# Transposing the quantised hidden rows by DMA after a second rounding pass on GpSimd

**Profiler page.** One profiled execution on the slowest core, in us unless ns is written; L12 is line 12 of the kernel. 1 busy time (PEld: TensorE's weight loads), 2 busy tenths in 40 slices (PEclk: granted clock), 3 DMA queues, 4 the chain that ended last, 5 costly groups with the idle time before them and its releaser, 6 DMA issues.

```text
span 167.0 us, 3705 instructions
## 1 busy us (share of the span) xinstructions
PE 141.1 (85%) x1044; PEld 112.5 (67%) x1044; DVE 141.1 (85%) x392; ACT 129.4 (77%) x403; POOL 85.6 (51%) x123
## 2 busy tenths in 40 slices
PE   5995969979999999579978994489899999999651
PEld 5984849949999999479867862256555665555530
DVE  0459999988899889987999999987999999999921
ACT  3068598598999999677897966837999999999730
POOL 6050543937788999999684716421342222332220
PEclk9999999999999999999999999959999999999999
DMA  4999997000000000000000000000101011010111
GB/s 125 330 386 386 370 365 270 2 4 0 0 0 2 4 0 0 2 0 0 0 2 4 0 0 0 0 2 0 63 4 63 11 52 63 0 63 0 65 63 63
DMA packets 8334, 11.53 MB, mean 69 GB/s; under 512 B 577, under 2 KB 6914, under 8 KB 8322
## 3 DMA queue, kind: packets, MB, share of 16 engines
q1 hardware_dynamic: 8114, 11.28, 19.8%
q10 hardware_dynamic: 208, 0.12, 0.3%
HBM read 9.29 MB, written 2.10 MB: 68 GB/s over the span
## 4 chain that ended last, share of the span: by engine, by line
PE 26%; DVE 25%; ACT 19%; POOL 17%; issue 10%; ACTq 1%; POOLq 0%; DVEq 0%
ACT g_relu L455 8%; PE bank L858 7%; PE bank L886 6%; ACT hq_t L467 6%; POOL probs L294 4%; PE bank L828 3%; DVE h_amax L731 3%; POOL xt_lo L311 3%; POOL w_sb L331 3%; ACT xq_t L474 3%; DVE neg_max L549 2%; PE bank L906 2%; DVE h_sb L726 2%; PE bank L984 2%; PE bank L871 2%
## 5 line engine op out<-in xcount | busy, mean ns | idle before, releaser
L403 ACT ACTIVATE expd<-bank,exp_bias,rstd 128x77 f32<-128x77 f32 x128 | 51.2, 435 | 2.1 <-DVE exp_bias L559 2.1
L964 PE MATMUL bank<-w_q,xq_t 128*128 128x512 bf16 x128 | 33.7, 388 | 7.6 <-DVE h_sb L726 7.4
L340 POOL TENSOR_SCALAR h_rounded<-h_sb,h_mul 128x1024 f32<-128x1024 f32 x16 | 18.0, 1126 | 40.4 <-DVE h_mul L744 40.4
L403 ACT ACTIVATION_READ_ACCUMULATOR expd<-bank,exp_bias,rstd 128x1 f32 x128 | 28.8, 225 | 0.0
L455 ACT ACTIVATE g_relu<-bank 128x512 f32<-128x512 f32 x32 | 19.0, 593 | 7.1 <-PE bank L964 7.0
L964 PEld LDWEIGHTS bank<-w_q,xq_t 128*128 128x128 bf16 x128 | 10.4, 98 | 20.5 <-DVE h_sb L726 8.6
L294 POOL TENSOR_TENSOR probs<-expd,inv_sum 128x512 f32<-128x512 f32 x16 | 16.8, 1052 | 13.1 <-DVE inv_sum L564 11.6
L726 DVE TENSOR_TENSOR h_sb<-bank,g_sq 128x512 f32<-128x512 f32 x32 | 21.9, 685 | 1.3 <-ACT g_sq L461 1.3
L886 PE MATMUL bank<-bw_hi,pt_hi 128*128 128x256 f32 x80 | 20.4, 290 | 2.9 <-DVE x_sb L584 1.8
L461 ACT ACTIVATE g_sq<-g_relu 128x512 f32<-128x512 f32 x32 | 20.2, 631 | 1.0
L392 ACT ACTIVATE pt_hi<-bank 128x384 fp32r<-128x384 f32 (+1 forms) x32 | 12.2, 435 | 10.6 <-PE bank L871 10.4
(11 more groups left out here) (96 smaller groups left out, 306.4 us busy)
## 6 DMA issues: line engine op xcount, KB each, us to landing
xt_sb<-x_t SPq DMA_DIRECT2D x4, 512.0 KB, 10.2
x_sb<-x SPq DMA_DIRECT2D x8, 256.0 KB, 9.4
out<-x_sb SPq DMA_DIRECT2D x16, 128.0 KB, 1.9
w_sb<-wg_t SPq DMA_DIRECT2D x1, 1024.0 KB, 9.0
w_sb<-wu_t SPq DMA_DIRECT2D x1, 1024.0 KB, 12.1
w_sb<-wd_t SPq DMA_DIRECT2D x1, 1024.0 KB, 14.4
wq_sb<-wq_t SPq DMA_DIRECT2D x1, 512.0 KB, 5.4
wo_sb<-wo SPq DMA_DIRECT2D x1, 512.0 KB
```

Of the source, the lines that this page charges most:

```text
L340: pool.tensor_scalar(h_rounded[:, u, :], h_sb[:, u, :], h_mul[:, u:u + 1], MAGIC, ALU.mult, ALU.add).then_inc(hr_done, 1)
L403: last = act.activation(expd[:, u, h * CTX:(h + 1) * CTX], ps[:, col:col + CTX], ACT.Exp, bias=exp_bias[:, u, h:h + 1], scale=rstd[:, bass ...
L964: last = pe.matmul(bank[2 * f + m][:, :], xq_t[:, u, k, :], w_q[:, 2 * m + k, f * HF:(f + 1) * HF], start=(k == 0), stop=(k == KD - 1))
```

**Starting point.**

| what | value |
|---|---|
| median of the runs | 170.72 us |
| the profiled execution: own time / span | 168.9 us / 167.0 us |
| busy over the span: PE, DVE, ACT, POOL | 141.1, 141.1, 129.4, 85.6 us |
| busy from 125 to 135 us: PE, DVE, ACT, POOL | 9.43, 9.57, 9.81, 2.56 us |
| granted PE clock: 105 to 115 us / 115 to 167 us | 0.83 / 1.00 |
| chain that ended last, by engine | PE 26%, DVE 25%, ACT 19%, POOL 17%, issue 10% |

**Task.**

```python
def act_quant(x):
    scale = 127.0 / jnp.clip(jnp.max(jnp.abs(x), axis=-1, keepdims=True), EPS, None)
    return jnp.clip(jnp.round(x * scale), -128.0, 127.0) / scale
def weight_quant(w):
    scale = 1.0 / jnp.clip(jnp.mean(jnp.abs(w)), EPS, None)
    return jnp.clip(jnp.round(w * scale), -1.0, 1.0) / scale
def bitlinear(x, w):
    return act_quant(x) @ weight_quant(w).T
def ffn(x, w_gate, w_up, w_down):
    g = bitlinear(x, w_gate)
    u = bitlinear(x, w_up)
    h = jnp.square(jax.nn.relu(g)) * u
    return bitlinear(h, w_down)
x = x + cross_attention(layernorm(x), ctx)
x = x + ffn(layernorm(x), w_gate, w_up, w_down)
```

**Patch.** GpSimd rounds h in two passes: the first as before, the second subtracts the constant and writes the integers as bf16 to h_q. A DMA issued by SP transposes h_q into one of four slots of hq_t, which lies in the space of the gate weights' f32 copy. The down product of a tile is made two steps behind, alternately in two banks, and DVE adds it three steps behind. The rounding of x moves from DVE to GpSimd from tile 2 on. The last tile (15) keeps the path over PE and ACT. The stores are issued by SP between the transposes.

```diff
         h_rounded = sb("h_rounded", [P, 2, FF])
-        hq_t = sb("hq_t", [P, 2, KF, P], BF16)
+        h_q = sb("h_q", [P, 2, FF], BF16)
         PT_CUT = (slice(0, 3), slice(3, PT))
-        ht_ps = [bank[4 + u][:, :].bitcast(F16) for u in range(2)]
+        ht_ps = bank[5][:, :].bitcast(F16)
         xq_ps = bank[6][:, 0:P].bitcast(F16)
+        down_ps = (bank[7][:, 0:D], bank[4][:, 0:D])
+        hq_t = w_sb[:, 0:2, :].rearrange("p c n -> p (c n)").bitcast(BF16).rearrange(
+            "p (s k q) -> p s k q", s=SLOTS, k=KF)
...
         yunit_done = sem("yunit_done")
-        hr_done, ht_done, ht_copied = sem("hr_done"), sem("ht_done"), sem("ht_copied")
+        hr_done, hq_done = sem("hr_done"), sem("hq_done")
+        ht_in = [sem(f"ht_in{u}") for u in range(2)]
+        ht_done, ht_copied = sem("ht_done"), sem("ht_copied")
         down_done, y_done, stored = sem("down_done"), sem("y_done"), sem("stored")
...
-            with sp.Fori(0, PER_BATCH) as i:
-                sp.wait_ge(y_done, i * B + B)
-                for b in range(B):
-                    sp.dma_start(out_view[:, bass.ds(i, 1), b, :],
-                                 x_sb[:, bass.ds(i * B + b, 1), :]).then_inc(stored, 16)
+            def transpose_h(t, n):
+                sp.wait_ge(hq_done, t + 1)
+                if after(t, SLOTS):
+                    sp.wait_ge(down_done, t - SLOTS + 1)
+                sp.dma_start_transpose(hq_t[:, n, :, :], h_q[:, n % 2, :]).then_inc(ht_in[n % 2], 16)
+            def store(t):
+                sp.wait_ge(y_done, t + 1)
+                sp.dma_start(out_view[:, t // B, t % B, :], x_sb[:, t, :]).then_inc(stored, 16)
+            for t in range(TILES + 2):
+                if t < TILES - 1:
+                    transpose_h(t, t % SLOTS)
+                if t >= 2:
+                    store(t - 2)
             sp.wait_ge(stored, 16 * TILES)
...
                 if after(t, 2):
-                    pool.wait_ge(ht_done, t - 1)
+                    pool.wait_ge(hq_done, t - 1)
                 pool.sem_inc(pool_waited, 1)
                                    ALU.add).then_inc(hr_done, 1)
+            def narrow_h(t, u, pair):
+                pool.wait_ge(hr_done, t + 1)
+                if after(t, 2):
+                    pool.wait_ge(ht_in[u], pair * 16)
+                pool.tensor_scalar(h_q[:, u, :], h_rounded[:, u, :], 1.0, -MAGIC, ALU.mult,
+                                   ALU.add).then_inc(hq_done, 1)
+            def round_x(t, u):
+                one = bass.ds(t, 1)
+                pool.wait_ge(xqt_done, t - 1)
+                pool.tensor_scalar(x_rounded[:, u, :].unsqueeze(1), xc_sb[:, one, :], x_mul[:, one], MAGIC, ALU.mult,
+                                   ALU.add).then_inc(xr_done, 1)
...
                     invert_std2(0)
+                if t == TILES - 2:
+                    pool.wait_ge(least_done, 1)
+                    round_x(2, 0)
+                if t == TILES - 1:
+                    round_x(3, 1)
                 if t == TILES:
                     round_h(0, 0)
+                    narrow_h(0, 0, 0)
             invert_std2(1)
+            round_x(4, 0)
             round_h(1, 1)
-            with pool.Fori(1, PER_BATCH) as pair:
-                round_h(2 * pair, 0)
-                round_h(2 * pair + 1, 1)
+            narrow_h(1, 1, 0)
+            round_x(5, 1)
+            pool.wait_ge(least_done, 2)
+            for t in range(2, TILES):
+                round_h(t, t % 2)
+                if t < TILES - 1:
+                    narrow_h(t, t % 2, t // 2)
+                if inside(t + 4):
+                    round_x(t + 4, t % 2)
...
-            def copy_ht(t, u):
-                act.wait_ge(ht_done, t + 1)
-                if after(t, 2):
-                    act.wait_ge(down_done, t - 1)
-                act.activation(hq_t[:, u, :, :].rearrange("p k q -> p (k q)"), ht_ps[u], ACT.Copy,
+            def copy_last_ht():
+                act.wait_ge(ht_done, 1)
+                act.wait_ge(down_done, TILES - SLOTS)
+                act.activation(hq_t[:, SLOTS - 1, :, :].rearrange("p k q -> p (k q)"), ht_ps, ACT.Copy,
                                bias=-F16_ZERO).then_inc(ht_copied, 1)
...
                     gate_square(t + 2, 1)
-                if inside(t):
-                    copy_ht(t, u)
...
                 ff_step(t, t % 2)
+            copy_last_ht()
...
                 dve.wait_ge(down_done, t + 1)
-                dve.scalar_tensor_tensor(x_sb[:, one, :], bank[7][:, 0:D].unsqueeze(1), y_unit[:, one],
+                dve.scalar_tensor_tensor(x_sb[:, one, :], down_ps[u].unsqueeze(1), y_unit[:, one],
                                          x_sb[:, one, :], ALU.mult, ALU.add).then_inc(y_done, 1)
                     gated(t + 1, 1 - u, 1)
-                if after(t, 2):
-                    finish(t - 2, u)
                 if inside(t + 1) and after(t, -1):
                     magnitude_h(t + 1, 1 - u)
+                if after(t, 3):
+                    finish(t - 3, 1 - u)
                 if inside(t + 1) and after(t, -1):
...
                     unit_y(t + 1, 1 - u)
-                if inside(t + 4):
-                    round_x(t + 4, u)
...
             ff_step(1, 1)
+            ff_step(2, 0)
             with dve.Fori(1, PER_BATCH - 2) as pair:
-                ff_step(2 * pair, 0)
                 ff_step(2 * pair + 1, 1)
-            for t in range(TILES - 4, TILES):
+                ff_step(2 * pair + 2, 0)
+            for t in range(TILES - 3, TILES):
                 ff_step(t, t % 2)
-            for t in range(TILES - 2, TILES):
+            for t in range(TILES - 3, TILES):
                 finish(t, t % 2)
...
-            def transpose_h(t, u):
-                pe.wait_ge(hr_done, t + 1)
-                if after(t, 2):
-                    pe.wait_ge(ht_copied, t - 1)
+            def transpose_last_h():
+                pe.wait_ge(hr_done, TILES)
                 for k in range(KF):
-                    half_words = h_rounded[:, u, k * P:(k + 1) * P].bitcast(F16)[:, 0:2 * P:2]
-                    last = pe.transpose(ht_ps[u][:, k * P:(k + 1) * P], half_words, ident16[:, :])
+                    half_words = h_rounded[:, 1, k * P:(k + 1) * P].bitcast(F16)[:, 0:2 * P:2]
+                    last = pe.transpose(ht_ps[:, k * P:(k + 1) * P], half_words, ident16[:, :])
                 last.then_inc(ht_done, 1)
-            def down(t, u):
-                pe.wait_ge(ht_copied, t + 1)
-                if after(t, 1):
-                    pe.wait_ge(y_done, t)
+            def down(t, n, pair):
+                if isinstance(t, int) and t == TILES - 1:
+                    pe.wait_ge(ht_copied, 1)
+                else:
+                    pe.wait_ge(ht_in[n % 2], (pair + 1) * 16)
+                if after(t, 2):
+                    pe.wait_ge(y_done, t - 1)
                 for k in range(KF):
                     rhs = w_q[:, 4 + k // 4, (k % 4) * D:(k % 4 + 1) * D]
-                    last = pe.matmul(bank[7][:, 0:D], hq_t[:, u, k, :], rhs, start=(k == 0), stop=(k == KF - 1))
+                    last = pe.matmul(down_ps[n % 2], hq_t[:, n, k, :], rhs, start=(k == 0), stop=(k == KF - 1))
                 last.then_inc(down_done, 1)
-            def ff_step(t, u):
+            def ff_step(t, n, pair):
+                u = n % 2
                 if inside(t + 2):
                     gate_up(t + 2, u, 1)
-                if inside(t):
-                    transpose_h(t, u)
-                if after(t, 1):
-                    down(t - 1, 1 - u)
+                if after(t, 2):
+                    down(t - 2, (n - 2) % SLOTS, pair - 1)
...
             pe.wait_ge(pt_lo_done, 2 * TILES)
-            ff_step(0, 0)
+            ff_step(0, 0, 0)
             pe.wait_ge(x1_done, TILES)
             pe.wait_ge(w_quantised, WCH)
-            ff_step(1, 1)
-            with pe.Fori(1, PER_BATCH - 2) as pair:
-                ff_step(2 * pair, 0)
-                ff_step(2 * pair + 1, 1)
+            for t in range(1, 4):
+                ff_step(t, t, t // 2)
+            with pe.Fori(1, TILES // SLOTS - 1) as quad:
+                for n in range(SLOTS):
+                    ff_step(quad * SLOTS + n, n, quad * 2 + n // 2)
             for t in range(TILES - 4, TILES):
-                ff_step(t, t % 2)
-            down(TILES - 1, (TILES - 1) % 2)
+                ff_step(t, t % SLOTS, t // 2)
+            transpose_last_h()
+            for t in range(TILES - 2, TILES):
+                down(t, t % SLOTS, t // 2)
```

More of the change, by code:

```diff
@@ L58 @@
 WARM_UP = 7
+SLOTS = 4
 def build(nc, x, x_t, ctx_t, wq_t, wk, wv, wo, bo, wg_t, wu_t, wd_t, out):
@@ L967, in gate_up @@
                 last.then_inc(gate_up_done, 1)
-            def transpose_h(t, u):
-                pe.wait_ge(hr_done, t + 1)
-                if after(t, 2):
-                    pe.wait_ge(ht_copied, t - 1)
-                for k in range(KF):
```

(22 more changed lines are left out.)

**Outcome.** Change in run time: +1.0%.

The changed kernel takes 170.99 us, the median of 20 runs (169.21 to 173.73), and the kernel before, timed beside it, 169.14 us (167.70 to 170.90). The ratio is 1.0105, 95% interval 1.0080 to 1.0131: slower by one per cent, where 168.1 us and a gain had been forecast. The profiled execution took 171.39 us with a span of 169.5 us at a mean granted TensorE clock of 0.940. The runs of the changed kernel spread with that clock: the five at 0.98 took 169.21 to 170.27 us, the eight at 0.95 or less 171.39 to 173.73. The trace is one of the latter, and what it says of the clock holds for those.

The account below looks back on a forecast made before the run. The prediction took VectorE (DVE) as the only full engine, with a floor of 3.25 us a tile. From 170.7 us it took 3.9 for the steady stage and added 1.3 for the end: 168.1 us, range 165.3 to 176.

Parts of the forecast that it names:

- VectorE becomes the only full engine: Feed-forward steady stage: VectorE's floor 3.59 - 0.34 = 3.25 us a tile, 0.3 us gained for about 13 tiles, 3.9 us.
- The transpose takes 4 us: Transposing DMA of h, 256 KB: estimated 4 us, hidden in the steady stage, where roughly 5 us fit.
- The end costs 1.3 us: After tile 14's second pass and transpose (near 162.6), last addition near 165.2 instead of 163.9: 1.3 us back.
- the sum: Whole kernel: 170.7 - 3.9 + 1.3, about 168.1 us.
- More work on GpSimd costs nothing as long as it fits: Steady stage: GpSimd's two passes and rounding of x, about 2.6 us a tile, fit into 3.25 us.
- The strongest way to slower: Steady stage: 7 us transpose plus second pass, 8.4 us every two tiles; 4.2 us a tile, about 183 us; slower 0.28.

**Why the prediction was wrong.**

The main cause, outright: the steady stage, which was to give 3.9 us, gave 0.9 us in the traces (35.65 us after 36.51), because a ring of operations over two tiles held it, and by the order of the operations the work that the change removed was not in that ring. The end then lost 3.1 us, and the kernel came out 1% slower. Just ahead of the steady stage the scales of x lost another 1.5 us, of which 1.25 us was made up before the steady stage began. With tile 14 kept on TensorE and ScalarE like tile 15, the ratio to the kernel before went from 1.0105 to 0.9982; with GpSimd kept quiet while the scales of x are made, to 0.9976. Either mended alone makes the kernel level with the one before (both intervals hold 1); with both it was 0.9873 (0.9755 to 0.9991). That gain came at the end and at the scales, and not in the steady stage from which it had been forecast.

- *VectorE becomes the only full engine and a tile takes 3.25 us, a gain of about 0.3 us a tile, 3.9 us in all.* This is the step that failed. The sum of VectorE's operations was near enough: where nothing in the trace makes them wait they take 0.78 + 2.37 = 3.15 us a tile. But they were not the floor: a tile takes 3.487 us after 3.568 before, 0.08 us gained. What holds it is a ring over two tiles, 6.98 us long, that runs through VectorE, TensorE and five ScalarE operations in their program order, the copy of x among them. With transpose and copy of x moved forward, out of the ring, a tile took 3.351 us. The removed copy of h stood on ScalarE behind the second square and the rounding of x on VectorE ahead of the second gating product, both outside the ring. The ring could be read before the change: it took 7.18 us there, as long as ScalarE and VectorE each took for their operations of two tiles, and its only part that became clearly shorter is the last stretch on VectorE, 2.54 to 2.38 us, where the addition now stands behind the maximum. Moving the copy of x behind the second square made a worse ring, of one tile and 3.96 us, and 177.38 us in all.
- *The transpose takes 4 us and is hidden in the steady stage.* Right: it took 3.1 us from issue to landing, TensorE did not wait for it between 120 and 150 us, and two passes and x on GpSimd took 2.64 us a tile, as estimated (2.6).
- *The end costs 1.3 us, by the late transpose.* Right that the end pays for the transpose, too small in size: 3.13 us. The second pass ended at 158.54, as forecast (158.6), and the transpose of the last DMA tile landed near 163.3, 4.4 us after issue (forecast 162.6). The larger part of what the sum lacked was the clock in this execution: TensorE idled twice for about 2 us, the granted clock fell to 0.50, and the last two down products took 3.26 us instead of about 1.9. With idle products in those waits the clock stayed at 1.00 and the trace showed an end of 9.06 instead of 10.56 us; the timed gain was only 0.3%, inside the noise, so the clock's share in the time is settled only as not the whole. An idle TensorE did not bring the clock down every time: with the copy of x behind the second square it waited 2.35 us there, and the clock stayed at 1.00.
- *More work on GpSimd costs nothing as long as it fits.* The prediction counted GpSimd's time and not what it does to VectorE. Two small VectorE operations that make the scales of x took 1.07 and 0.96 us instead of 0.17 and 0.12, each until a GpSimd pass over h ended, and the next gating products stood behind them on VectorE. With GpSimd's passes moved behind them they were back at 0.17 and 0.12 us. The Trainium skill, page "SBUF — State Buffer", section "SBUF: two separate sides", says that VectorE and GpSimd share a pair of SBUF ports as an exclusive lock for a whole instruction, and that VectorE asks for it with two SBUF inputs or in a two-port mode. The trace agrees as to the whole instruction, with ends 20 and 10 ns apart; in which mode the operation with one input ran, it does not show. In the steady stage the same passes did not lengthen VectorE's large operations: the gating product, which also reads PSUM, took 0.69 us before and after, and the maximum 1.21 and 1.22 us.
- *The strongest way to slower was a transpose of 7 us.* It did not happen; the slower time came from the end and the scales, which stood in no rival.

The 1.25 us made up between the scales and the steady stage come and go with the loss itself: with GpSimd quiet the scales took 3.0 us instead of 5.0 in the traces, and the next stretch 10.9 to 11.0 instead of 9.8 to 10.4. Why the work there takes up a part of what the scales lose or gain was not tried. The sum also started from 170.7 us, where the kernel before took 169.14 beside the changed one; that moved the forecast time and not its sign. The measured 170.99 us lay within the stated range (165.3 to 176), on the other side of the kernel before from the forecast.

**What to carry to other kernels.**

When the two fullest engines are relieved at once, follow one item of work from an operation back to the same operation and add up its ring, in program order on every engine, before taking the next engine's busy time as the new floor. Here the trace of the kernel before already had the ring, as long as each of the two engines took for its work. A transfer that a longer pipeline hides in the middle is paid in full at the drain, and here the granted matmul clock also fell to half behind the wait; let every tile that cannot be hidden take the short path, not only the last one. Before moving passes to GpSimd, look for short VectorE operations on the critical path that will run beside them.

**What the hardware showed that was not expected.**

- A DMA transpose of 128 x 1024 bf16 from SBUF to SBUF took 3.1 us in the median from issue to landing, beside the stores; most stood 1.24 us on the issuing queue. The last one of the changed kernel took 4.4 us, and 4.2 us with idle products on TensorE. In the other kernels that kept it the down product behind it started 3.1 to 3.8 us after the issue. What makes the last one late was not tried.
- VectorE operations on 8 columns took 0.84 and 0.90 us longer beside a running GpSimd operation, while the gating product (0.69 us) and the maximum (1.22 us) kept their time beside such passes.
- TensorE stood idle for 2.35 us ahead of a down product at the end of two kernels; behind it the granted clock fell to 0.50 in the one (171.39 us) and stayed at 1.00 in the other (178.41 us). What made the difference is open.
- GpSimd's pass from f32 to bf16 over 128 x 1024 was slightly faster than the one to f32: 1.045 against 1.118 us.
